# Splitting the next layer's projection weights over three items, into a second pair of buffers

**Trace summary.** The page is one execution under the profiler, slowest core; times in us unless marked ns, Lnnn a source line. Parts: engine busy times, 40 slices in busy tenths (PEclk is TensorE's granted clock), DMA queues, the critical chain, the costliest instruction groups (busy, mean ns, idle before and its releaser), DMA issues. The chain is left out here.

```text
span 910.3 us, 43904 instructions; the slowest of 8 cores (898.6 to 910.3 us)
## 1 busy us (share of the span) xinstructions
PE 772.3 (85%) x17906; PEld 626.8 (69%) x17906; DVE 768.4 (84%) x3173; ACT 626.5 (69%) x2426; POOL 356.8 (39%) x623
## 2 busy tenths in 40 slices
PE   6677889989999989989998678888888888888686
PEld 2346778778778877878877556767667767676553
DVE  7686978888898998897882389999999999999675
ACT  2136889999999999998998245555555555555343
POOL 0087668768768778867872200000000000000112
PEclk9777999999999999999999655555555555555699
DMA  5114132332431421423320000000000000000000
GB/s 160 49 44 106 39 102 63 106 92 63 116 93 37 141 81 50 123 56 87 106 50 25 12 24 4 4 4 4 5 4 5 5 5 4 5 4 5 1 1 12
DMA packets 26569, 43.11 MB, mean 47 GB/s; under 512 B 6504, under 2 KB 9600, under 8 KB 26368
## 3 DMA queue, kind: packets, MB, share of 16 engines
q1 hardware_dynamic: 26368, 40.31, 16.2%
HBM read 21.15 MB, written 0.26 MB: 24 GB/s over the span
## 5 line engine op out<-in xcount | busy, mean ns | idle before, releaser
L1826 DVE TENSOR_SCALAR sb_rec_scaled_w<-sb_keep_lru_w,sb_rec_state 128x128 f32<-128x128 f32 x1024 | 246.1, 281 | 1.6
L1519 PE MATMUL ps_keep_turned<-sb_rec_factor,sb_rec_scaled_w 128*32 128x1 f32 x4088 | 146.4, 202 | 51.0 <-ACT sb_rec_factor L1732 8.6
L1732 ACT ACTIVATE sb_rec_factor<-ps_keep_turned 128x1 f32<-128x1 f32 x512 | 87.7, 171 | 129.8 <-PE ps_keep_turned L1519 121.6
L1519 PEld LDWEIGHTS ps_keep_turned<-sb_rec_factor,sb_rec_scaled_w 128*32 128x32 f32 x4088 | 102.9, 140 | 97.9 <-DVE sb_rec_scaled_w L1826 71.4
L870 ACT ACTIVATE sb_lay_prob<-ps_lay_bankS,sb_lay_nmax,sb_lay_rn 128x64 f32<-128x64 f32 x384 | 151.5, 425 | 3.9 <-DVE sb_lay_nmax L1182 3.7
L605 PE MATMUL ps_lay_bankA<-sb_keep_wqkv,sb_lay_xs 128*128 128x512 f32 x432 | 138.8, 441 | 14.6 <-DVE sb_lay_xs L1109 7.0
L1872 DVE TENSOR_TENSOR_SCAN sb_rec_state<-sb_rec_factor,sb_rec_state 128x2 f32<-128x2 f32 x1024 | 143.2, 160 | 9.2 <-ACT sb_rec_factor L1732 5.2
L1013 POOL TENSOR_TENSOR sb_lay_rot<-sb_lay_rot,sb_lay_rotb 128x512 f32<-128x512 f32 x96 | 123.2, 1294 | 8.0 <-DVE sb_lay_rotb L1139 6.4
L605 PEld LDWEIGHTS ps_lay_bankA<-sb_keep_wqkv,sb_lay_xs 128*128 128x128 f32 x432 | 77.0, 201 | 30.2 <-DVE sb_lay_xs L1109 10.6
L870 ACT ACTIVATION_READ_ACCUMULATOR sb_lay_prob<-ps_lay_bankS,sb_lay_nmax,sb_lay_rn 128x1 f32 x384 | 86.6, 226 | 0.0
L542 POOL TENSOR_TENSOR sb_lay_prob<-sb_lay_prob,sb_lay_rsum 128x512 f32<-128x512 f32 x48 | 50.0, 1043 | 77.2 <-DVE sb_lay_rsum L1190 77.1
(11 more groups left out here) (319 smaller groups left out, 1765.8 us busy)
## 6 DMA issues: line engine op xcount, KB each, us to landing
sb_keep_vwin<-sb_keep_vtok SPq DMA_DIRECT2D x96, 128.0 KB, 2.4
sb_keep_wraw<-att_wqkv SPq DMA_DIRECT2D x36, 256.0 KB, 5.1
sb_keep_vwin<-sb_keep_vtok SPq DMA_DIRECT2D x96, 64.0 KB, 2.1
sb_lay_wo<-att_wo SPq DMA_DIRECT2D x6, 512.0 KB, 4.8
sb_lay_w<-ffn_w SPq DMA_DIRECT2D x6, 384.0 KB, 5.1
sb_keep_wraw<-moe_w SPq DMA_DIRECT2D x6, 256.0 KB, 5.3
sb_lay_w<-ffn_w SPq DMA_DIRECT2D x6, 192.0 KB, 5.2
sb_keep_scale<-att_scale SPq DMA_DIRECT2D x6, 128.0 KB, 6.1
```

The source lines that it names most:

```text
L1519: last = pe.matmul(out[m:m + COLS, :], weights[:, m:m + COLS], src, start=start, stop=stop, skip_group_check=True)
L1732: act.activation(factor[n][:, 1, t:t + 1], column(n, t), ACT.Sigmoid, scale=-1.0).then_inc(kept_scaled[n], 1)
L1826: dve.tensor_scalar(scaled_w[n][:, t % 2, :], w[:, W_HF[n], :], v[n][:, t:t + 1], None, ALU.mult).then_inc(kept_scaled[n], 1)
```

**Old kernel.**

- median of 3 runs: 911.2 us (910.49 to 913.57)
- profiled execution: 912.11 us, span of its slowest core 910.3 us
- attention layers: about 44 to 514 us of the span
- recurrence: from 521 us to about 880 us
- PE / DVE / ACT / POOL busy in the span: 772.3 / 768.4 / 626.5 / 356.8 us
- ACT busy, 70 to 140 us: 55.50 of 70 us
- ACT busy, 220 to 300 and 300 to 380 us: 76.84 and 77.85 of 80 us
- ACT busy, 380 to 440 and 440 to 480 us: 56.36 of 60 and 39.20 of 40 us
- DVE busy, 220 to 300 and 300 to 380 us: 71.13 and 71.38 of 80 us

**Computes.**

```python
x = fsmn(input)                       # (8, 512, 128), then a layer norm
for l in range(6):                    # local attention and gated FFN
    qkv = shift_tokens(x) @ Wqkv[l]   # 128 x 3072
    q, k, v = split(qkv, 3); q, k = rotary(l2norm(q)), rotary(l2norm(k))
    x = x + local_attention(q, k, v) @ Wo[l]          # windows of 32, 16 heads
    hg = layernorm(x) @ W1[l] + b1[l]; a, gate = split(hg, 2)
    x = x + (a * gelu(gate)) @ W2[l] + b2[l]
x = lru_stack(norm(x_in + x))         # two recurrent layers, 512 steps
out = norm(x + experts(x))            # 8 experts, top 2, and a shared one
```

**Modification.** A second pair of weight buffers is added, and layer l uses pair l % 2. The six splits of layer l + 1 are no longer all placed around the last item of layer l, but two behind each of its items 0, 1 and 2. The raw weights of layer l + 2 are transferred at the last item of layer l. The lists of all five engines and the order in which they share the turning banks are rewritten; the operations in them are the same. The entry into the recurrence stands at other lags (on DVE 8 to 10, before 6 to 7).

```diff
-    LAST_LAG = 13
+    LAST_LAG = 43
-        wqkv = keep["wqkv"]
+        odd = [f.sb(f"wqkv_odd{i}", [P, NBLK, BANK], F32R) for i in range(2)]
+        wqkv = [(keep["wqkv"][i], odd[i]) for i in range(2)]
...
-        GROUPS = [("t", 1, 1), ("p", 0, 2), ("t", 2, 1), ("v", 0, 2),
-                  ("t", 3, 1), ("p", 1, 2), ("u", 0, 3), ("v", 1, 2),
-                  ("t", 0, 0)]
+        GROUPS = [("v", 1, 5), ("t", 1, 3), ("t", 0, 3), ("p", 0, 4),
+                  ("t", 2, 3), ("v", 0, 4), ("t", 3, 3), ("p", 1, 4),
+                  ("u", 0, 5)]
...
-                if u == 1:
-                    qkv_weights(l + 1)
+                if i == 0:
+                    qkv_weights(1)
+                if u == UNITS - 1 and l + 2 <= DEPTH:
+                    qkv_weights(l + 2)
...
             def split_hi(l, j):
                 act.wait_ge(w_in[j], 16 * (l + 1))
-                if l:
-                    act.wait_ge(qk_ps if j < NQK else v_ps, l * UNITS * NQK - NQK + j + 1 if j < NQK else l * UNITS * NV - NV + j - NQK + 1)
-                act.activation(wqkv[HI][:, j, :], wraw[:, j, :], ACT.Copy).then_inc(w_hi, 1)
+                if l > 1:
+                    act.wait_ge(qk_ps if j < NQK else v_ps, (l - 1) * UNITS * NQK - NQK + j + 1 if j < NQK else (l - 1) * UNITS * NV - NV + j - NQK + 1)
+                act.activation(wqkv[HI][l % 2][:, j, :], wraw[:, j, :], ACT.Copy).then_inc(w_hi, 1)
-            def next_weights(s, blocks, lag):
-                if item(s, lag) is not None and (s - lag) % UNITS == UNITS - 1:
-                    for j in blocks:
-                        if s - lag < ITEMS - 1 or j < NQK:
-                            split_hi((s - lag) // UNITS + 1, j)
+            def next_weights(s, lag):
+                i = item(s, lag)
+                if i is None:
+                    return
+                l, u = divmod(i, UNITS)
+                for j in range(2 * u, min(2 * u + 2, NBLK if l + 1 < DEPTH else NQK)):
+                    split_hi(l + 1, j)
```

The entry on the list of TensorE, of which the same is to be seen on the other engines (item 23 passes `ffn_output` at step 26 before and at step 29 after; u = 0 is at step 20 + lag, u = 1 one step later):

```diff
             for s in steps():
...
-                output(s, 3)
-                project_qk(s, 0, 0)
-                u = entering(s, 6)
+                values(s, 1, 5)
+                ffn_output(s, 6)
...
+                output(s, 5)
+                project_qk(s, 0, 2)
+                u = entering(s, 10)
+                if u is not None:
+                    entry.pe_spread(pe, 2 * u)
...
+                u = entering(s, 10)
                 if u is not None:
                     entry.pe_variance(pe, 2 * u + 1)
...
-                u = entering(s, 6)
+                u = entering(s, 10)
                 if u is not None:
                     entry.pe_candidate(pe, u)
...
-                u = entering(s, 5)
+                u = entering(s, 9)
                 if u is not None:
                     pe.wait_ge(v_out, NV * ITEMS)
                     entry.pe_deviation(pe, u)
...
-                ffn_output(s, 3)
-                turn_qk(s, 0, 0)
-                u = entering(s, 5)
-                if u is not None:
-                    entry.pe_spread(pe, 2 * u)
```

More of the change, by code:

```diff
@@ L604, in project @@
                 for n, (a, c) in enumerate(((HI, HI), (HI, LO), (LO, HI))):
-                    last = pe.matmul(bank[:, :], xs[a][:, i % 2, :], wqkv[c][:, j, :], start=(n == 0), stop=(n == 2))
+                    last = pe.matmul(bank[:, :], xs[a][:, i % 2, :], wqkv[c][l % 2][:, j, :], start=(n == 0), stop=(n == 2))
                 return last
@@ L781, in _ @@
             for s in steps():
-                project_v(s, 1, 1)
-                output(s, 3)
-                project_qk(s, 0, 0)
-                u = entering(s, 6)
+                project_v(s, 0, 3)
+                values(s, 1, 5)
+                ffn_output(s, 6)
+                project_v(s, 1, 3)
+                turn_qk(s, 1, 3)
+                output(s, 5)
[3 more added lines that the diff above has]
+                    entry.pe_spread(pe, 2 * u)
+                deviation(s, 5)
+                turn_qk(s, 0, 3)
+                project_qk(s, 1, 2)
+                turn_p(s, 0, 4)
+                variance(s, 5)
+                u = entering(s, 10)
                 if u is not None:
                     entry.pe_variance(pe, 2 * u + 1)
-                deviation(s, 3)
-                turn_qk(s, 1, 1)
-                turn_p(s, 0, 2)
-                u = entering(s, 6)
+                u = entering(s, 10)
                 if u is not None:
                     entry.pe_spread(pe, 2 * u + 1)
[L794 to L797, removed]
+                u = entering(s, 10)
                 if u is not None:
                     entry.pe_candidate(pe, u)
-                u = entering(s, 5)
+                project_qk(s, 2, 2)
+                turn_qk(s, 2, 3)
+                u = entering(s, 9)
                 if u is not None:
@@ L803, in _ @@
                     entry.pe_deviation(pe, u)
[L804 to L808, removed]
-                u = entering(s, 5)
+                values(s, 0, 4)
+                spread(s, 5)
+                turn_qk(s, 3, 3)
+                u = entering(s, 9)
                 if u is not None:
                     entry.pe_variance(pe, 2 * u)
[L812 to L817, removed]
-                ffn_output(s, 3)
-                turn_qk(s, 0, 0)
-                u = entering(s, 5)
-                if u is not None:
-                    entry.pe_spread(pe, 2 * u)
+                project_qk(s, 3, 2)
+                gates(s, 5)
+                scores(s, 3)
+                turn_p(s, 1, 4)
+                ups(s, 5)
         @block.scalar
@@ L926, in _ @@
             for s in steps():
-                square(s, 1, 1)
-                u = entering(s, 7)
+                gelu(s, 1, 5)
+                copy_p(s, 1, 4)
+                gelu(s, 2, 5)
+                u = entering(s, 10)
                 if u is not None:
                     entry.act_tanh_tanh(act, u)
[L931 to L934, removed]
+                exponentials(s, 0, 3)
@@ L935, in _ @@
+                copy_o(s, 1, 4)
+                u = entering(s, 9)
+                if u is not None:
+                    entry.act_tanh(act, u)
+                exponentials(s, 1, 3)
+                exponentials(s, 2, 3)
+                square(s, 0, 1)
+                copy_qk(s, 1, 2)
+                centred_square(s, 4)
+                copy_qk(s, 0, 2)
+                square(s, 1, 1)
+                u = entering(s, 8)
                 if u is not None:
                     entry.act_square(act, u)
+                copy_p(s, 0, 3)
@@ L937, in _ @@
+                exponentials(s, 3, 3)
+                u = entering(s, 8)
+                if u is not None:
+                    entry.act_copy(act, u)
+                copy_qk(s, 2, 2)
+                copy_o(s, 0, 3)
                 affine(s, 4)
-                copy_o(s, 0, 3)
                 copy_qk(s, 3, 2)
                 square(s, 2, 1)
+                u = entering(s, 8)
+                if u is not None:
+                    entry.act_square_x(act, u)
                 square(s, 3, 1)
@@ L942, in _ @@
                 gelu(s, 0, 4)
[L943 to L965, removed]
+                next_weights(s, 1)
         @block.gpsimd
@@ L1058, in _ @@
             for s in steps():
+                normalise(s, 0, 10)
+                add(s, 3, 9)
+                norm(s, 2, 9)
+                norm(s, 3, 9)
+                ln_root(s, 11)
                 normalise(s, 1, 10)
-                add(s, 1, 8)
-                u = entering(s, 13)
+                u = entering(s, 43)
                 if u is not None:
                     entry.pool_root(pool, 2 * u)
-                u = entering(s, 13)
+                u = entering(s, 43)
                 if u is not None:
                     entry.pool_root(pool, 2 * u + 1)
+                add(s, 0, 8)
                 table_of(s, 7)
+                add(s, 1, 8)
+                add(s, 2, 8)
                 newton(s, 8)
[L1069 to L1076, removed]
+                if s == ITEMS + 9:
                     b3_parts()
-                if s == ITEMS + 9:
+                if s == ITEMS + 10:
                     b3_picks()
@@ L1084, in split_lo, with next_weights @@
                 dve.wait_ge(w_hi, l * NBLK + j + 1)
[L1085 to L1091, removed]
+                dve.tensor_tensor(wqkv[LO][l % 2][:, j, :], wraw[:, j, :], wqkv[HI][l % 2][:, j, :].bitcast(F32), ALU.subtract).then_inc(w_lo, 1)
+            def next_weights(s, lag):
+                i = item(s, lag)
+                if i is None:
+                    return
+                l, u = divmod(i, UNITS)
+                for j in range(2 * u, min(2 * u + 2, NBLK if l + 1 < DEPTH else NQK)):
+                    split_lo(l + 1, j)
             def halves(src, u):
@@ L1255, in _ @@
             for s in steps():
-                squares(s, 3, 2)
-                rotate_cos(s, 2, 2)
-                u = entering(s, 6)
```

(41 more changed lines are left out.)

**Predicted.** ScalarE was taken to set the pace in the attention layers, busy 77.04 of 80 us, so only its idle time could be won. 911.2 - 12 + 6 = about 905 us; predicted 905.5 us, between 897 and 915 us.

**After the run.** Slower: a run takes 1.4% more time than it did.

The changed kernel took 926.96 us (median of 4 runs, 923.06 to 935.6) against 912.38 us (4 runs, 910.49 to 914.19). The ratio is 1.0135, with a 95% interval of 1.0101 to 1.0169: slower by 1.4%. Medians and ranges here take in every execution, the ratios leave out the few in which the cores of a die ran at a lower clock as a whole (the 935.6 us is one). In the profiled runs the slowest core's span grew from 910.3 to 925.7 us, and the mean of the eight spans from 904.8 to 916.1 us.

The account below looks back on a forecast made before the run.

Parts of the forecast that it names:

- 12 in the layers: Attention layers: ScalarE's idle time at layer boundaries shrinks; 9 of 12.7 us back, plus 3 us at the first boundary.
- 6 at the end: Between last items and recurrence: the entry costs 10 us more, the last items run some 4 us faster; costs 6 us.
- The step that failed at the end: the relief of the last items: Last attention items: they run free of the entry's waits, some 4 us less.
- 8 to 9 us a unit: Entry into the recurrence: two units one behind the other take 17 us in place of 6.9.
- the projection would find its weights long made: Start of each layer: with one pair of splits a step, the next layer's first projection no longer waits for them.
- the boundaries of the layers: ScalarE's idle time from 140 to 480 us, about 12.7 us, put down to layer boundaries; 9 us expected back.
- VectorE's 19 us in a crowded step: Two pairs of splits in one step make VectorE 19 us against ScalarE's 16.9 to 19; one pair gives 16.5 against 18.0.
- The rival: Layers keep their idle time, VectorE's slack shrinking to 1.5 us, and the end costs 7: 916 us; slower had 0.22.

**Why the prediction was wrong.**

The change was forecast to make the kernel faster, 905.5 us (911.2 less 12 in the layers, plus 6 at the end). It became slower, 927.0 against 912.4 us.

**The main cause.** The entry into the recurrence, a chain of hops between the engines for each of two units of tokens, stood beside the last attention items and now stands behind them. Of the measured 1.4% it is nearly the whole: the time from the last x of the layers to the start of the recurrence grew from 6.9 to 18.5 us on the mean of the cores, 11.6 us more. With only the entry's operations put back to their old places, the changed kernel took 912.8 us against 913.4 of the kernel before (ratio 0.9985, 0.9959 to 1.0011); with only the entry moved late in the old kernel, that took 925.2 us (ratio 1.0127). One run undoes the slowdown, the other makes it.

**The step that failed at the end: the relief of the last items.** The prediction had the gap grow by some 10 us and took 4 us off it, as the last items would run free of the entry's waits. The growth was well sized: 8 to 9 us a unit was forecast, 8.7 us was measured between the first variances of the two units, and the gap became 18.5 us where 17 was forecast. No row stood behind these 4 us, and the runs show next to none of them: the last layer took 60.8 us with the late entry in the old lists against 60.5 without, and 57.6 against 58.2 us in the new. The entry's steps may have lain in time that the last items spent waiting for each other anyway; that was not shown. So the end cost 11 to 12 us and not 6.

**The step that failed in the layers: the transfer was never put on the clock.** The prediction said that the projection would find its weights long made, and booked 12 us. It asked when the splits are needed, but not when the raw weights arrive. A split sits in ScalarE's list, and ScalarE is the engine that sets the pace. On the slowest core of the changed kernel the first split comes at 48.8 us while its transfer is issued at 58.29 us, behind eight copies of values on the same queue: ScalarE waited 12.9 us for it on the mean of the cores and 5.8 us for later ones, and the layers ended only 1.1 us earlier than before. With the entry back and that one transfer sent at the start of the block, the kernel took 903.2 us against 911.2 (ratio 0.9885, 0.9863 to 0.9908; against 0.9985 with the entry back alone), and the layers ended 11.4 us earlier than before (497.5 against 508.9). So a gain of the forecast size was in the new lists, and the late first transfer alone hid 8.8 us of it (the layers end at 506.3 us with the entry back and that transfer late).

**Right in sum, wrong in its place.** The prediction had 9 of its 12 us come from the boundaries of the layers and 3 from the first. Measured with the first transfer early, it was the other way: 8.6 us by the end of item 3 (151.9 against 160.5 us) and 2.8 us in all twenty items behind it. And 6.8 of the 8.6 us were won by the end of the very first item (98.4 against 105.2 us), so they are the pipeline's filling and not a boundary between layers. That this kernel's 11.4 us come near the 12 us forecast is luck in good part. Behind it the fourth and fifth layers gave 1.1 and 1.4 us (70.6 us each against 71.8 and 72.0), near the 1.8 forecast, and the last 1.8 us, but the second and third lost 1.5 us together (of ScalarE's waits for transfers there are 5.0 us in all, in these layers and the later ones). Nor is the even spread by itself the reason, as was argued from VectorE's 19 us in a crowded step: with the second buffers, the spread splits and the change's transfers in the old lists the kernel took 939.9 us (ratio 1.0283). It waited 15.0 us for the first transfer, but behind that too its second to fifth layers took 2.5 to 4.0 us more each. The rewritten lists are needed for the gain; how much of it they would give without the spread was not run, nor why they fill the pipeline faster.

**The rival.** The strongest way to the other side was that the layers keep their idle time and the end costs 7 us, 916 us. Its first half came true, though by the transfers and not by VectorE's slack; its end of 7 us, too, was below the 11 to 12 measured. On the slowest core some 4 us more were added than on the mean (15.4 against 11.3 us of span): it is the core with 9.2 us of later waits for transfers, and with 17.1 us at the lower clock between 90 and 450 us, against 7.7 on the mean of the cores.

**What to carry to other kernels.**

When work is moved ahead ("one layer earlier"), put on the clock also what it needs: the transfer must be issued before the consumer's list reaches it, and a wait for it in the list of the engine that sets the pace stops all behind it. When a list is rewritten, look at its end: a chain of small hops that ran beside other work costs its whole length once it stands alone, and the work that it left need not become faster. Judge a bundle of changes by taking each part alone; here the one with the idea, sent with its late first transfer into the old lists, lost 2.8%, the late entry lost 1.3%, and with the entry back and the first transfer early the rest won 1.2%.

**What the runs showed of the hardware.**

A pause of the feeding engine was followed by the lower clock. On the slowest core of the changed kernel TensorE stood still for 4.62 us, up to 202.81 us, while ScalarE waited for a transfer; from 202 to 209 us it was granted 0.51 of its clock, the level of 1.2 GHz. Where TensorE stopped for 2.97 us, up to 175.59 us, it was granted 0.50 from 178 to 185 us.

TensorE also stood still mostly within runs of small matmuls, with no releaser shown, up to 3.5 us at a time. Of 263 such stops over 0.8 us in six kernels, 259 ended 1.2 to 1.7 us after a 16 KB packet of the queue that carries instructions had ended; there are some 55 such packets a core in the 360 us looked at, so chance would put about 8% of the stops there. So TensorE most likely waited for its next instructions.

Where bulk transfers are sent matters for these stops. Two kernels differed only in whether the weights of layer 2 and later were sent ahead of the window copies or behind them. Sent ahead, ScalarE waited for none of them (5.0 us behind), but the stops came to 13.6 us a core against 5.4, TensorE spent 19.6 us between 90 and 450 us at the lower clock against 3.4, and the kernel was 8 us slower. By what way the transfers hold the instructions up was not tried.
